# A fused conditioning, gating, adapter and int8 kernel: another order at its head, another order of the blocks, and the last additions shared with GpSimd

## The diff under test

At the head, the normalised rows of block 0 are transposed into two banks each. ScalarE reads one copy and writes the high part with the affine step in the same operation, VectorE applies the affine step to the other copy and subtracts. The addition of epsilon to the variance goes from GpSimd to ScalarE. GpSimd makes the diagonals of block 1 before the low part of w_in's first gate half instead of after it. The first w_in product runs its eight high passes before its four low ones. Of the filler matmuls (`keep_warm`), 13 instead of 11 come first, 4 remain before the first transposes, and the 2 and the 4 behind them are gone. The loads of x's block 1 and w_in's second pair are issued ahead of the first per-state diagonal loads, two gathers earlier. In block 0 w_in's second z half comes before its second gate half.

In the middle, the calls of all engines are in another order: w_out, the adapter, the projection and ffn of a block come later among the w_in products of the following blocks.

At the end, VectorE instead of ScalarE rounds the last tile, ffn of block 6 comes before the adapter of the last tile, ffn of the last block's first tile comes before the transpose of its second, and GpSimd instead of VectorE adds bias and residual of the first tile.

```diff
@@ sync
-            sp.wait_ge(zeroed, 1)
-            sp.wait_ge(state_done, 1)
-            conditioning(2, 0, 2)
             sp.wait_ge(gathered, 1)
             sp.dma_start(xrow[:, 1], x_dram[1]).then_inc(in_x[1], 16)
             sp.dma_start(win[:, 1, 0], t_in["win"][:, 1, 0]).then_inc(in_win[1][0], 16)
+            sp.wait_ge(gathered, 2)
             sp.dma_start(win[:, 1, 1], t_in["win"][:, 1, 1]).then_inc(in_win[1][1], 16)
             sp.dma_start(wout[:, :, :], t_in["wout"]).then_inc(in_wout, 16)
+            sp.wait_ge(zeroed, 1)
+            sp.wait_ge(state_done, 1)
+            conditioning(2, 0, 3)
...
@@ tensor
+                for part, ready in (((bank_o, bank_z[1])[t], xnt0_ps), ((bank_z[0], bank_g[1])[t], xnt0_copy)):
+                    for k in range(KD):
+                        last = nc.tensor.transpose(part[:, 0, k * P:(k + 1) * P], xn[:, t, k * P:(k + 1) * P],
+                                                   ident[:, :])
+                    last.then_inc(ready, 1)
...
+            def w_in_first():
+                for c in range(2):
+                    cut = slice(c * P, (c + 1) * P)
+                    for k in range(KD):
+                        high_mm(bank_g[0][:, c, :], (win_hi[:, 0, 0, k, cut], win_lo[:, 0, 0, k, cut]),
+                                (xnt_hi[:, 0, k, :],), c == 0 and k == 0, skip_group_check=True)
+                pe.wait_ge(xnlo0_done, TILES)
+                for c in range(2):
+                    cut = slice(c * P, (c + 1) * P)
+                    for k in range(KD):
+                        last = mm(bank_g[0][:, c, :], win_hi[:, 0, 0, k, cut], xnt_lo[:, 0, k, :], start=False,
+                                  stop=k == KD - 1, skip_group_check=True)
+                return last
...
             mix_first(1)
+            decay_transpose()
             keep_warm(4)
             xn_transpose_first(0)
-            keep_warm(2)
             xn_transpose_first(1)
-            decay_transpose()
             mix(1)
-            keep_warm(4)
             w_in_gate(0, 0)
             w_in_z(0, 0)
+            w_in_z(0, 1)
             xn_transpose(1)
             w_in_gate(0, 1)
-            w_in_z(0, 1)
             w_in_gate(1, 0)
...
             lora_a(7, 0)
+            ffn(6)
+            lora_a(7, 1)
             project(7, 0)
-            lora_a(7, 1)
             lora_b(7, 0)
-            q_transpose(6)
             project(7, 1)
             lora_b(7, 1)
-            ffn(6)
             q_transpose(7, 0)
+            ffn(7, 0)
             q_transpose(7, 1)
-            ffn(7, 0)
             ffn(7, 1)
@@ vector
+                if n == TILES - 1:
+                    dve.wait_ge(yinv_done, b + 1 + n)
+                    nc.vector.tensor_scalar(qf_last[:, :], y_bank(b, u)[:, n, :], yinv[:, cut], ROUND,
+                                            ALU.mult, ALU.add).then_inc(qf_second, 1)
...
-            finish_last(0)
-            finish_last(1)
+            finish_second()
@@ scalar
+                for k in range(KD):
+                    last = nc.scalar.activation(
+                        xnt_hi[:, 0, k, rows], (bank_o, bank_z[1])[t][:, 0, k * P:(k + 1) * P], ACT.Identity,
+                        bias=gb[:, KD + k:KD + k + 1], scale=gb[:, k:k + 1])
+                last.then_inc(xnhi0_done, 1)
@@ gpsimd
+            def finish_first():
+                b = LAST
+                half = f16[:, b % 2, 0, :]
+                pool.wait_ge(f1_done, b + 1)
+                nc.gpsimd.tensor_tensor(half, f1[:, b % 2, 0, :], fbias[:, :], ALU.add).then_inc(f16_first, 1)
+                pool.wait_ge(f16_first, 1)
+                nc.gpsimd.tensor_tensor(xrow[:, b, 0, :], half, xrow[:, b, 0, :], ALU.add).then_inc(out_first, 1)
...
             inverse_std_first(1)
+            diagonal_second()
             win_low(0, 0)
-            diagonal_second()
             win_low(0, 1)
```

More of the change, by code:

```diff
@@ L274, in _ @@
                 sp.dma_start(out_dram[b], xrow[:, b]).then_inc(out_done, 16)
-            for t in range(TILES):
-                sp.wait_ge(out_last, t + 1)
-                sp.dma_start(out_dram[LAST][:, t, :], xrow[:, LAST, t, :]).then_inc(out_done, 16)
+            sp.wait_ge(out_first, 1)
+            sp.dma_start(out_dram[LAST][:, 0, :], xrow[:, LAST, 0, :]).then_inc(out_done, 16)
+            sp.wait_ge(out_second, 1)
+            sp.dma_start(out_dram[LAST][:, 1, :], xrow[:, LAST, 1, :]).then_inc(out_done, 16)
             sp.wait_ge(out_done, 16 * (LAST + TILES))
@@ L361, in w_in_gate @@
                     pe.wait_ge(gclip_done[p], b)
+                if b == 0 and p == 0:
+                    w_in_first().then_inc(g_ps[p], 1)
+                    return
                 w_in(bank_g[p][:, 0, :], b, p, 0, 0)
@@ L409, in x1_transpose @@
                 u = parts(b)[n]
-                if b == LAST and n == 0:
+                if n == 0 and b > 0:
                     pe.wait_ge(xam_done, b)
@@ L505, in _ @@
             w_in_z(1, 0)
+            w_in_gate(1, 1)
+            w_in_z(1, 1)
+            xn_transpose(2)
             w_out(0, 0)
-            w_in_z(1, 1)
             w_out(0, 1)
-            w_in_gate(1, 1)
+            w_in_gate(2, 0)
+            mix(3)
             x1_transpose(0)
-            xn_transpose(2)
+            w_in_z(2, 0)
+            w_in_gate(2, 1)
+            w_in_z(2, 1)
+            xn_transpose(3)
             w_out(1, 0)
+            w_out(1, 1)
             lora_a(0)
+            w_in_gate(3, 0)
@@ L514, in _ @@
+            mix(4)
             project(0)
+            x1_transpose(1)
+            w_in_gate(3, 1)
             lora_b(0)
-            mix(3)
-            w_in_gate(2, 0)
-            w_in_z(2, 0)
+            xn_transpose(4)
+            w_in_z(3, 1)
+            w_in_z(3, 0)
+            w_in_gate(4, 0)
+            mix(5)
             q_transpose(0)
-            w_out(1, 1)
-            w_in_gate(2, 1)
-            x1_transpose(1)
+            w_in_gate(4, 1)
             ffn(0)
-            xn_transpose(3)
@@ L525, in _ @@
-            w_in_z(2, 1)
             lora_a(1)
+            w_out(2, 0)
+            w_out(2, 1)
+            w_in_z(4, 0)
             project(1)
-            w_in_gate(3, 0)
+            w_in_z(4, 1)
+            x1_transpose(2)
+            xn_transpose(5)
             lora_b(1)
[L530 to L538, removed]
@@ L539, in _ @@
-            xn_transpose(4)
             w_out(3, 0)
             lora_a(2)
+            mix(6)
+            q_transpose(1)
+            w_in_gate(5, 0)
+            ffn(1)
+            w_out(3, 1)
             project(2)
-            w_in_gate(4, 0)
+            x1_transpose(3)
             lora_b(2)
[L545 to L548, removed]
+            w_in_z(5, 0)
+            w_in_gate(5, 1)
+            xn_transpose(6)
             q_transpose(2)
-            w_in_gate(4, 1)
@@ L551, in _ @@
-            x1_transpose(3)
+            w_in_z(5, 1)
+            lora_a(3)
             ffn(2)
-            xn_transpose(5)
             w_out(4, 0)
-            lora_a(3)
             project(3)
-            w_in_gate(5, 0)
+            mix(7)
             lora_b(3)
-            mix(6)
-            w_in_z(5, 0)
+            w_in_gate(6, 0)
             w_out(4, 1)
-            w_in_z(5, 1)
             q_transpose(3)
-            w_in_gate(5, 1)
+            w_in_z(6, 0)
+            ffn(3)
@@ L565, in _ @@
             x1_transpose(4)
-            ffn(3)
-            xn_transpose(6)
+            w_in_gate(6, 1)
+            w_in_z(6, 1)
+            xn_transpose(7)
+            lora_a(4)
             w_out(5, 0)
-            lora_a(4)
             project(4)
-            w_in_gate(6, 0)
+            w_out(5, 1)
+            w_in_gate(7, 0)
+            x1_transpose(5)
             lora_b(4)
[L573 to L581, removed]
             w_out(6, 0)
[L583 to L586, removed]
             w_in_z(7, 0)
             w_in_gate(7, 1)
+            q_transpose(4)
             w_out(6, 1)
+            ffn(4)
+            lora_a(5)
             w_in_z(7, 1)
+            project(5)
             x1_transpose(6)
-            q_transpose(5)
+            lora_b(5)
@@ L593, in _ @@
             w_out(7, 0)
             lora_a(6)
+            project(6)
+            lora_b(6)
+            q_transpose(5)
+            w_out(7, 1)
             ffn(5)
-            w_out(7, 1)
-            project(6)
             x1_transpose(7, 0)
-            lora_b(6)
+            q_transpose(6)
             x1_transpose(7, 1)
             lora_a(7, 0)
+            ffn(6)
+            lora_a(7, 1)
             project(7, 0)
-            lora_a(7, 1)
             lora_b(7, 0)
-            q_transpose(6)
@@ L636, in normalise_first, with affine_first @@
                                         rstd[:, t:t + 1], ALU.subtract, ALU.mult).then_inc(xn0_done, 1)
-            def affine_second():
-                dve.wait_ge(in_gb, 16)
-                dve.wait_ge(xnt0_ps, 2)
```

(354 more changed lines are left out.)

102 lines of the change are left out of this document (38 added, 64 removed).

## The computation

```python
h   = einsum('bct,bcd->bdt', x, w[conditions])        # 64 states, a 32x32 matrix each
xn  = layernorm(h) * gamma + beta
z, gate = split(xn @ W_in.T, 2)                       # 256 -> 2 x 512
o   = z * sigmoid(clip(z)) * softmax(-dt) * silu(clip(gate))
x1  = x + o @ W_out.T + h                             # 512 -> 256
y   = x1 @ W.T + scale * (x1 @ A[adapter].T) @ B[adapter].T
q, s = per_token_quant_int8(y)
out = x1 + (q @ weight.T * s * w_scale + bias).astype(float16)
```

## Where the time went without the edit

| what | value |
|---|---|
| median of 3 runs | 134.73 us (134.52 to 134.74) |
| the profiled execution's own time | 134.99 us |
| its span | 133.2 us |
| TensorE busy | 124.4 us, 93% |
| VectorE busy | 100.5 us, 75% |
| GpSimd busy | 80.6 us, 61% |
| ScalarE busy | 73.1 us, 55% |
| mean granted TensorE clock | 0.989 |
| share of the chain that ended last | PE 82%, DVE 7%, DMA 4%, POOL 3% |

### Its profile

The page is one execution under the profiler, slowest core; times in us unless marked ns, Lnnn a source line. Parts: engine busy times, 40 slices in busy tenths (PEclk is TensorE's granted clock), DMA queues, the critical chain, the costliest instruction groups (busy, mean ns, idle before and its releaser), DMA issues.

```text
span 133.2 us, 2825 instructions
## 1 busy us (share of the span) xinstructions
PE 124.4 (93%) x964; PEld 119.2 (89%) x964; DVE 100.5 (75%) x233; ACT 73.1 (55%) x137; POOL 80.6 (61%) x95
## 2 busy tenths in 40 slices
PE   6888999999999999999999999999999999999830
PEld 6777999999899999999999999999999999899710
DVE  3166869999996999489498849884997767975573
ACT  1934496938248736376266807781667363813540
POOL 7879458892365494726585846586466855663070
PEclk9999999999999999999999999999999999999995
DMA  3608717201501101103004020000200020002004
GB/s 80 189 14 198 253 42 182 71 6 54 133 3 38 51 6 53 39 4 82 8 5 159 0 79 5 0 0 18 69 0 0 0 79 5 0 0 79 0 0 158
DMA packets 9265, 7.19 MB, mean 54 GB/s; under 512 B 3555, under 2 KB 8483, under 8 KB 9252
## 3 DMA queue, kind: packets, MB, share of 16 engines
q1 hardware_dynamic: 8688, 6.89, 17.8%
q10 hardware_dynamic: 436, 0.07, 0.3%
q0 software_dynamic: 128, 0.07, 0.2%
HBM read 4.93 MB, written 2.10 MB: 53 GB/s over the span
## 4 chain that ended last, share of the span: by engine, by line
PE 82%; DVE 7%; DMA 4%; POOL 3%; issue 1%; ACT 1%; DVEq 0%; POOLq 0%
PE ps_g L286 6%; PE ps_g L347 6%; PE ps_g L287 6%; PE ps_z L287 5%; PE ps_z L347 5%; PE ps_z L286 5%; PE ps_o L286 5%; PE ps_o L287 5%; PE ps_o L385 5%; PE ps_h L325 5%; PE ps_y L454 4%; PE ps_h L332 2%; DMA wcond<-in_wcond,widx 2%; PE ps_y L290 2%; PE ps_a L415 2%; PE ps_y L291 2%
## 5 line engine op out<-in xcount | busy, mean ns | idle before, releaser
L1289 POOL TENSOR_TENSOR o_lo<-o,o_hi 128x512 fp32r<-128x512 f32 x15 | 19.3, 1287 | 22.4 <-ACT o_hi L1066 22.4
L1285 POOL TENSOR_TENSOR gsilu<-gclip,gsig 128x512 f32<-128x512 f32 x16 | 20.7, 1293 | 8.9 <-ACT gsig L1056 8.8
L679 DVE TENSOR_SCALAR gclip<-ps_g 128x512 f32<-128x512 f32 x16 | 11.0, 688 | 10.7 <-PE ps_g L347 10.7
L286 PE MATMUL ps_g<-xnt_hi,win_hi 128*128 128x256 f32 x66 | 17.9, 294 | 0.0
L287 PE MATMUL ps_g<-xnt_hi,win_lo 128*128 128x256 f32 x66 | 17.1, 282 | 0.0
L286 PE MATMUL ps_z<-xnt_hi,win_hi 128*128 128x256 f32 x62 | 17.1, 297 | 0.0
L1056 ACT ACTIVATE gsig<-gclip 128x512 f32<-128x512 f32 x16 | 10.1, 632 | 12.0 <-DVE gclip L679 12.0
L287 PE MATMUL ps_z<-xnt_hi,win_lo 128*128 128x256 f32 x62 | 16.1, 282 | 0.0
L1066 ACT CAST o_hi<-o 128x512 fp32r<-128x512 f32 x15 | 9.3, 619 | 11.8 <-DVE o L703 11.8
L286 PE MATMUL ps_o<-wout_hi,o_hi 128*128 128x256 f32 x60 | 15.7, 292 | 0.0
L1307 POOL TENSOR_TENSOR f<-f,fbias 128x512 f16<-128x512 f32 x7 | 9.0, 1292 | 10.6 <-DVE f L774 10.6
(11 more groups left out here) (189 smaller groups left out, 355.1 us busy)
## 6 DMA issues: line engine op xcount, KB each, us to landing
xrow<-in_x SPq DMA_DIRECT2D x8, 256.0 KB, 2.8
out<-xrow SPq DMA_DIRECT2D x7, 256.0 KB, 2.2
win<-in_win SPq DMA_DIRECT2D x4, 256.0 KB, 4.3
wdiag<-in_wcond SPq DMA_DIRECT2D x48, 4.0 KB, 1.5
wout<-in_wout SPq DMA_DIRECT2D x1, 512.0 KB, 6.8
wc<-in_wc SPq DMA_DIRECT2D x1, 256.0 KB, 3.9
out<-xrow SPq DMA_DIRECT2D x2, 128.0 KB, 2.0
la<-in_la SPq DMA_DIRECT2D x1, 128.0 KB, 2.8
```

Of the source, the lines that this page charges most:

```text
L286: mm(dst, stat[0], mov[0], start=start, stop=False, **kw)
L679: nc.vector.tensor_scalar(gclip[:, p], bank_g[p][:, :, :], 15.0, -15.0, ALU.min, ALU.max).then_inc(gclip_done[p], 1)
L1285: nc.gpsimd.tensor_tensor(gsilu[:, p], gclip[:, p], gsig[:, p], ALU.mult).then_inc(gsilu_done[p], 1)
L1289: nc.gpsimd.tensor_tensor(o_lo[:, p], o[:, p], o_hi[:, p].bitcast(F32), ALU.subtract).then_inc(olo_done[p], 1)
```

## On the chip

Faster: a run takes 1.3% less time than it did.

The kernel after takes 133.12 us in the median of 6 runs (132.93 to 133.89), the kernel before 134.74 us in the same measurement (6 runs). The ratio is 0.9874 with a 95% interval of 0.9843 to 0.9905: faster by 1.62 us. The profiled execution of after took 133.13 us; its span is 131.3 us, against 133.2 us before. The profiled execution of before, 134.99 us, lies 0.25 us above its median, so the two spans differ by 0.3 us more than the medians do.

What follows compares the result with a forecast made beforehand. The prediction took TensorE to bound the middle, leaving gains only at the head and behind the last matmuls. From 134.7 us it took 0.8 for the head and 0.8 for the end: 133.1 us, range 131.6 to 134.6 us.

Steps and rivals of the forecast that it cites:

- The middle is bound by TensorE, and another order gains nothing there.: Middle: TensorE is busy for 20.00 of 20 us with unchanged matmuls; another order can only keep or open waits.
- The head keeps 0.8 us of an earlier start.: Head: of w_in's first product starting about 1.4 us earlier, 0.8 us stays in the kernel's time.
- a danger: Middle: new lists make TensorE wait 0.3 us in each of eight blocks, giving 135.5 us; chance of slower 0.14.
- w_in's first product starts 1.4 us earlier.: Head: diagonals first and a filler dropped, so the mix overlaps making the low part; start about 1.4 us earlier.
- the steps that were counted: Head, before w_in's first product: GpSimd's low part 1.24 us, diagonals 0.59, TensorE's mix of block 1, fillers 0.89 us.
- Part of the start is given back because block 0 needs w_in's second pair and block 1's rows go through ScalarE and VectorE in turn.: First blocks: these needs let only 0.8 us of the about 1.4 us earlier start stay.
- GpSimd takes two additions, 0.85 us.: End: two of VectorE's four sequential additions, about 0.85 us, move to GpSimd, which works beside it.
- The first tile's ffn under the second tile's quantisation, 0.6 us.: End: the first tile's ffn and rescaling move under the second tile's quantisation, an estimated gain of 0.6 us.
- Block 6's ffn ahead of the adapter costs 0.45 us, the waits of the last transposes 0.2 us.: End: block 6's ffn no longer fills a wait behind the last adapter product, about 0.45 us; transpose waits about 0.2.
- 1.45 us less 0.65 us: End: gains of about 0.85 and 0.6 us against costs of about 0.45 and 0.2 us; 0.8 us kept.
- the sum of 133.1 us: Whole kernel: 134.7 less 0.8 at the head and 0.8 at the end, about 133.1 us.

## Looking back

### Why the time came out as predicted, and where a step was wrong

The main cause of the 1.62 us: 0.87 us come from the new head together with the new order of the blocks, and 0.75 us from the new end. With the new end alone undone the kernel took 133.87 us instead of 133.12, which leaves 0.87 us to the kernel before (134.74, 134.73 and 134.76 us in the three measurements). The kernel before with the new head alone took 134.72 us and with the new order alone 134.77 us, so by the medians neither carries the 0.87 us without the other. The interval of the head alone reaches from 0.8 us less than before to 0.1 us more, that of the order alone from 0.3 us less to 0.5 us more.

- *The middle is bound by TensorE, and another order gains nothing there.* Right: TensorE is busy for 20.00 us between 70 and 90 us before and after, and the new order alone measured 1.0008 of the time before.
- *The head keeps 0.8 us of an earlier start.* The size came out (0.87 us), but the step that gave it to the head failed: it took what is lost for a loss within block 0 and block 1's rows, whatever the order behind. With the head alone the medians show nothing kept (134.72 us). w_in's first product started 1.9 us earlier, block 2's mix 0.88 us earlier, and 0.6 us of that went where w_out of block 0 waited for GpSimd's low part. Moving block 1's second gate product in front of that w_out, and its second z product behind it, brought 134.72 to 134.23 us. So how much of the head's gain stays hangs on the order of the blocks, which the prediction had only as a danger. How the 0.87 us divide further is open: the new order alone made TensorE wait 0.3 us in block 1, a wait that is gone when the new head goes with it, and it saves 0.42 us at the end, as told below.
- *w_in's first product starts 1.4 us earlier.* It started 2.0 us earlier in the profiled executions. Part of the rest lies ahead of the steps that were counted: the first statistics started at 7.63 us instead of 8.23. In the profile of before, the two records of the first mix took 1.19 us together, in that of after 0.67, so some 0.5 us come from a faster first mix, whose cause is open. The two more fillers aren't what did it: with 11 fillers the kernel after took 133.14 us and its first mix 0.67 us as well.
- *Part of the start is given back because block 0 needs w_in's second pair and block 1's rows go through ScalarE and VectorE in turn.* Right as a mechanism, and on the chain that ended last it is VectorE's list that binds. In the profile of after (start us, us, what):

```profile
13.11 0.68 DVE stats L683 x2
...
14.06 0.57 DVE win_lo L817
14.63 0.60 DVE gclip L701
15.23 0.60 DVE xrow L692
15.83 0.60 DVE zclip L706
16.43 1.39 DVE win_lo L817
```

  It ends in the low part of w_in's second pair, and the second gate product of block 0 follows at 17.86 us. In the timeline this last subtraction takes 1.46 us and the first of the two, of the same shape, 0.66: it waited for GpSimd, as the last section shows, a wait that the prediction didn't count. TensorE's weight loads stood idle for 0.38 us ahead of that gate product. By block 2's mix (21.20 us, before 22.21) half of the 2.0 us was left.
- *GpSimd takes two additions, 0.85 us.* The mechanism is right, the term was too large: putting them back on VectorE cost 0.56 us, because the first tile's additions had filled a wait in which VectorE's next one stands for its own last result.
- *The first tile's ffn under the second tile's quantisation, 0.6 us.* Too large: with the additions at 0.56 us, the rest of the new end is worth 0.75 - 0.56, about 0.2 us, a difference of medians that is not clear of noise.
- *Block 6's ffn ahead of the adapter costs 0.45 us, the waits of the last transposes 0.2 us.* No run shows these two alone. With the new order alone the last adapter product started 0.32 us later than before (125.36 against 125.04), and that may hold the wait in block 1 too; but the span was 0.2 us shorter (133.0 against 133.2). An earlier ffn of block 6 let GpSimd finish that block before VectorE's last additions, and the residual that had taken 0.85 us took 0.42. The cost was paid back where nothing was expected.

The end was forecast as 1.45 us less 0.65 us; it measured 0.75 us, with block 6's ffn already counted among the 0.87. Two terms too large and one cost that came back cancelled. That the sum of 133.1 us was met so closely is in part luck: the head's share needs the order as well, and these terms of the end were off.

### What to carry to other kernels

A kernel whose middle is filled by one engine still has two places to win, and they behave differently: what is cut behind the last matmul shows in the time as far as it didn't fill a wait (0.85 us of additions were worth 0.56), what is started earlier at the head shows only if the lists of the other engines let the early blocks follow. So after moving a head forward, look for the first wait of the full engine behind it and put work there that doesn't need the late value; a gate product moved ahead of w_out and a z product moved behind it were worth 0.5 us here by the medians. An order measured with the old head and a head measured with the old order can both show no gain and still be worth 0.87 us together: before dropping either, measure the pair.

### What the runs showed of the hardware

VectorE, in an operation with two inputs in SBUF, and GpSimd, reading SBUF, wait for each other here. VectorE's two subtractions for w_in's second pair are the same operation on the same shape; in the timeline of after:

```profile
13.97 0.66 DVE L817 TENSOR_TENSOR win_lo<-win,win_hi 128x512 fp32r<-128x512 f32 x1
...
14.13 0.55 POOL L1298 TENSOR_TENSOR vareps<-meanvar,lneps 128x2 f32<-128x2 f32 x1 [0.69 <-DVE meanvar L687]
...
15.98 1.28 POOL L1309 TENSOR_TENSOR gsilu<-gclip,gsig 128x512 f32<-128x512 f32 x1
...
16.35 1.46 DVE L817 TENSOR_TENSOR win_lo<-win,win_hi 128x512 fp32r<-128x512 f32 x1
```

The first took 0.66 us. The second began 0.37 us into a multiplication of GpSimd and took 1.46: it ended at 17.81 us, 0.55 after GpSimd's end at 17.26, and the product of TensorE behind it started at 17.86. With only the new end undone the same subtraction began 0.60 us into GpSimd's multiplication:

```profile
16.32 1.29 POOL L1302 TENSOR_TENSOR gsilu<-gclip,gsig 128x512 f32<-128x512 f32 x1 [0.23 <-ACT gsig L1073]
...
16.92 1.24 DVE L808 TENSOR_TENSOR win_lo<-win,win_hi 128x512 fp32r<-128x512 f32 x1
```

It took 1.24 us and again ended 0.55 us after GpSimd's end (18.16 against 17.61). So it is a wait for the other's end, not a slower rate: whether the two overlap for 0.91 or for 0.69 us, the same 0.55 of 0.66 us is left. The residual of 0.85 us at the end of the kernel before is the same: it ended 0.28 us after GpSimd's addition, and where GpSimd was idle the operation took 0.43. It goes the other way too: GpSimd's small addition at 14.13 us began inside VectorE's first subtraction, ended 0.05 us after it and took 0.55 us, where the median of the seven in that profile is 0.20. VectorE's addition with one input in PSUM didn't wait: at 128.25 us in the kernel after it took 0.42 us while GpSimd was adding (128.01 to 128.68). The Trainium skill, "SBUF — State Buffer", section "Who interferes with whom", states that a VectorE instruction with two inputs in SBUF contends with a GpSimd instruction that reads SBUF, that this is an exclusive lock, and that the order of issue decides who blocks. The traces agree: the later one ended only after the other, by 0.55, 0.28 and 0.05 us.

The rate of the first mixes is open. The two records of the first mix took 1.19 us in the profiles of before and of the new order alone, which have the old head, and 0.67 us in those of the six kernels with the new head, with 13 fillers and with 11. TensorE's idle time ahead of them doesn't tell the two apart: 0.89 us before, 0.87 us in the kernel after with 11 fillers. The granted clock reads 1.00 between 7 and 9 us in the windows of before and of after, so that column doesn't show the difference, and no run here tells what made it.
